# Moving the clearing of the second head-row slot to an earlier place on GpSimd, in a one-core decoder kernel

**Profiler page.** The page is one execution under the profiler, slowest core; times in us unless marked ns, Lnnn a source line. Parts: engine busy times, 40 slices in busy tenths (PEclk is TensorE's granted clock), DMA queues, the critical chain, the costliest instruction groups (busy, mean ns, idle before and its releaser), DMA issues.

```text
span 648.2 us, 21460 instructions
## 1 busy us (share of the span) xinstructions
PE 609.2 (94%) x8338; PEld 572.2 (88%) x8338; DVE 471.9 (73%) x1133; ACT 385.9 (60%) x853; POOL 369.6 (57%) x404
## 2 busy tenths in 40 slices
PE   3978998999999899899999999999999999999997
PEld 3767887777788898789999999999999999999997
DVE  7685677885576798778768776687777777777672
ACT  3754666776676775666866657565456456455432
POOL 3521389796885797783655544645545645643233
PEclk9999999998999999899999999999999999999999
DMA  8844244344556542121112211101101100100000
GB/s 240 200 109 117 65 122 127 97 122 121 139 140 209 166 139 78 47 90 49 60 42 82 75 41 34 42 18 42 42 2 40 40 16 24 40 16 1 17 18 34
DMA packets 79719, 50.27 MB, mean 78 GB/s; under 512 B 23048, under 2 KB 79632, under 8 KB 79632
## 3 DMA queue, kind: packets, MB, share of 16 engines
q1 hardware_dynamic: 79632, 49.07, 26.9%
HBM read 23.88 MB, written 12.58 MB: 56 GB/s over the span
## 4 chain that ended last, share of the span: by engine, by line
PE 65%; issue 9%; DVE 9%; SPq 6%; ACT 5%; POOL 3%; DMA 2%; POOLq 0%; DVEq 0%; ACTq 0%
PE banks L729 52%; PE banks L851 4%; PE banks L782 4%; SPq L596 3%; PE banks L869 2%; POOL f_hT_lo L2090 2%; SPq L581 2%; ACT L1290 1%; PE banks L887 1%; DMA attn_scratch<-h_wn 1%; DVE m_hT_lo L1659 1%; DMA n_v<-in_L_attn_Wv_dram 1%; PE banks L794 1%; DVE f_hs L1830 1%; ACT m_g L1290 1%
## 5 line engine op out<-in xcount | busy, mean ns | idle before, releaser
L2090 POOL TENSOR_TENSOR f_hT_lo<-f_hs,f_hT_hi 128x512 fp32r<-128x512 f32 x64 | 86.9, 1359 | 112.8 <-ACT f_hT_hi L1403 112.8
L2106 POOL TENSOR_TENSOR h_rh<-h_ms,mhalf 128x16 f32<-128x16 f32 x32 | 95.5, 2991 | 0.4
L1830 DVE SCALAR_TENSOR_TENSOR f_hs<-banks,nbic,f_h 128x256 f32<-128x256 f32 x128 | 54.6, 479 | 47.4 <-PE banks L729 47.4
L729 PE MATMUL banks<-woT_hi,f_hT_lo 128*128 128x256 f32 x256 | 74.4, 291 | 0.3 <-POOL f_hT_lo L2090 0.3
L729 PE MATMUL banks<-f_adT_hi,lbT_lo 128*128 128x256 f32 x256 | 73.7, 288 | 0.6 <-DVE f_adT_lo L1818 0.6
L729 PE MATMUL banks<-f_adT_lo,lbT_hi 128*128 128x256 f32 x256 | 72.3, 283 | 0.0
L729 PE MATMUL banks<-f_adT_hi,lbT_hi 128*128 128x256 f32 x256 | 72.3, 283 | 0.0
L729 PE MATMUL banks<-f_xT_hi,wiT_lo 128*128 128x256 f32 x256 | 71.7, 280 | 0.0
L729 PE MATMUL banks<-f_xT_lo,wiT_hi 128*128 128x256 f32 x256 | 71.5, 279 | 0.0
L729 PE MATMUL banks<-f_xT_hi,wiT_hi 128*128 128x256 f32 x256 | 71.5, 279 | 0.0
L729 PE MATMUL banks<-woT_hi,f_hT_hi 128*128 128x256 f32 x256 | 71.1, 278 | 0.0
(11 more groups left out here) (268 smaller groups left out, 1959.7 us busy)
## 6 DMA issues: line engine op xcount, KB each, us to landing
h_qk<-p_qk SPq DMA_DIRECT2D x64, 128.0 KB, 3.5
xin<-in_x_dram SPq DMA_DIRECT2D x16, 256.0 KB, 3.2
h_v<-p_v SPq DMA_DIRECT2D x128, 32.0 KB
attn_scratch<-h_wn SPq DMA_DIRECT2D x16, 256.0 KB, 2.9
m_w<-attn_scratch SPq DMA_DIRECT2D x16, 256.0 KB, 4.2
m_x<-in_x_dram SPq DMA_DIRECT2D x16, 256.0 KB, 3.4
x_scratch<-m_y SPq DMA_DIRECT2D x16, 256.0 KB, 2.5
c_x<-x_scratch SPq DMA_DIRECT2D x16, 256.0 KB, 2.7
```

The source lines that it names most:

```text
L729: ins = pe.matmul(acc, left(a), right(b), start=first and n == 0, stop=last and n == 2, skip_group_check=skip)
L1830: ins = dve.scalar_tensor_tensor(out=f_hs[:, j % 2, c * T:(c + 1) * T], in0=bank[HB[j]][:, c * T:(c + 1) * T], scalar=nbic[:, f:f + 1], in ...
L2090: pool.tensor_tensor(lo, f_hs[:, j % 2], hi.bitcast(F32), ALU.subtract).then_inc(f_hlo, 1)
L2106: pool.tensor_tensor(h_rh[:, H * i:H * i + H], h_ms[:, H * i:H * i + H], mhalf[:, 0:H], ALU.pow).then_inc(h_rhd, 1)
```

**Old kernel.**

| | before |
|---|---|
| median of 3 runs | 651.78 us (649.95 to 654.33) |
| the profiled execution | 649.95 us, span 648.2 us |
| TensorE matmuls busy | 609.2 us, 94% of the span |
| VectorE busy | 471.9 us, 73% |
| ScalarE busy | 385.9 us, 60% |
| GpSimd busy | 369.6 us, 57% |
| chain that ended last | PE 65%, issue 9%, DVE 9%, SPq 6%, ACT 5%, POOL 3%, DMA 2% |
| mean granted clock of TensorE | 0.992 |

**Computes.**

```python
x = x + attn(layernorm(x)); x = x + xattn(layernorm(x), ctx); x = x + ffn(layernorm(x))

def attn(x, Wq, Wk, Wv, lambda_params, g1, g2, g3, W1, W2):
    xn = _rms(x, g1)
    Q, K, V = (einsum('bsf,ef->bse', xn, W).reshape(b, s_len, 16, 16) for W in (Wq, Wk, Wv))
    Q1, Q2 = split(elu(Q), 2, axis=-1)
    K1, K2 = split(elu(K), 2, axis=-1)
    kv1 = einsum('bshe,bshd->bsed', K1, V) * SCALE      # over the heads of one token
    kv2 = einsum('bshe,bshd->bsed', K2, V) * SCALE
    w1 = einsum('bshe,bsed->bshd', Q1, kv1)
    w2 = einsum('bshe,bsed->bshd', Q2, kv2)
    attn = (1.0 - LAMBDA_INIT) * _rms(w1 - lmb * w2, g2)
    attn = _rms(attn.reshape(b, s_len, 256), g3) + attn
    return gelu(attn @ W1.T) @ W2.T + attn
```

**Patch.** On GpSimd the clearing of slot 1 of `h_qk` moves from behind the last `p_final` of unit 0 to a place behind `p_rstds` of unit 0, ahead of the wait for the turned weights. On SyncE the first transfer into `h_qk` waits for all five clearings instead of four, and the wait of unit 1 for the fifth goes.

```diff
-        CLEARED = 4
+        CLEARED = 5
...
                         if b == 0 and not u.has(1):
                             sp.wait_ge(s_cleared, CLEARED)
-                            apart(sp)
-                        if b == 0 and u.has(1) and not u.has(2):
-                            sp.wait_ge(s_cleared, CLEARED + 1)
                             apart(sp)
                         sp.wait_ge(p_fin, nth(u, 4, 2 * b + 2))
...
             pool.memset(head_rows[0][:, weights:], 0.0).then_inc(s_cleared, 1)
             go(0, p_rstds)
+            pool.memset(head_rows[1], 0.0).then_inc(s_cleared, 1)
             pool.wait_ge(s_turn, QKV)
             pool.memset(head_rows[0][:, 0:weights], 0.0).then_inc(s_cleared, 1)
             go(1, p_rstds)
             go(0, p_final(0), p_final(1))
             adapters_set()
             go(0, p_final(2), p_final(3))
-            pool.memset(head_rows[1], 0.0).then_inc(s_cleared, 1)
             go(2, p_rstds)
             go(1, p_final(0), p_final(1))
```

**Outcome.** The kernel now needs 0.55% more time.

| | before | after |
|---|---|---|
| median | 651.78 us (646.48 to 657.72, 15 runs) | 655.34 us (650.86 to 657.14, 15 runs) |
| ratio after to before | | 1.0055, 95% interval 1.0035 to 1.0076 |
| the profiled execution | 649.95 us, span 648.2 us | 654.88 us, span 653.2 us |
| mean granted clock of TensorE | 0.992 | 0.989 |

The kernel became slower by 0.55%, some 3.6 us. That is inside 1%, but clear of the spread of the runs, and above the range of 648.5 to 654.8 us.

The account below looks back on a forecast made before the run. VectorE's weight splits and TensorE's products bound the first 36 us, then TensorE, busy 94% of the span. Path terms summed to 0 us, contention plus or minus 0.5 us: 651.7 us, range 648.5 to 654.8, mostly run spread.

Parts of the forecast that it names:

- Taking the memset away at its old place gains nothing: GpSimd, 28.11 to 31.63 us: removing the 3.52 us memset only lengthens the 3.76 us idle time after it; gain 0.
- The second memset and GpSimd's next work have slack: GpSimd's start: next memset some 0.6 us late, ending near 13.1 us; 5.46 us idle before 17.91 us swallows the delay.
- SyncE's wait for all five clearings costs nothing: SyncE's first transfer into the rows starts at 22.7 us, over 9 us after all five clearings; nothing added.
- the contention: Memset beside unit 0's normalisation (1.04 us slack) and first weight splits (on the chain): plus or minus 0.5 us.
- The tail that I named: Start of chain: memset holds VectorE its full 3.52 us, nothing returned, about 655.3 us; slower by over 1% given 3%.

**Why the prediction was wrong.**

The change moved a 3.5 us clearing on GpSimd from 28 us to about 8 us in the execution, right behind the small computation that releases VectorE's normalisation of the first unit. I forecast 651.7 us, in a range of 648.5 to 654.8; 655.34 us was measured, ratio 1.0055 (1.0035 to 1.0076).

**The main cause.** VectorE's normalisation, a `tensor_scalar` from SBUF to SBUF, doesn't get in while a GpSimd memset runs. The first of its four instructions took 4.895 us instead of 0.41: the 3.51 us of the moved memset plus the 1.38 us of the one queued behind it. With the memset left where it was put and only that normalisation written as `scalar_tensor_tensor`, the four took 1.67 us beside it and the kernel 651.05 us against 650.31 for the kernel before, ratio 1.0004 (0.9969 to 1.0038).

This agrees with the Trainium skill, "SBUF — State Buffer", section "Who interferes with whom": VectorE in a two-port mode and GpSimd need the same pair of SBUF ports, whoever issues first has it for the whole instruction, and the other blocks entirely; `tensor_scalar` is among the instructions that can take such a mode. Here the memset starts at 7.73 us and the normalisation at 7.81, and the normalisation waits. One thing comes out otherwise than by this rule: the second memset starts at 11.18 us, after the normalisation, and still goes ahead of it, so that the hold lasts until 12.7 us and not until 11.2. The measurement decides. The same section lets a VectorE instruction with two SBUF inputs go on beside a GpSimd instruction that only writes; the `scalar_tensor_tensor` shows it, with 0.48 us each beside the memset.

**What was right.**
- *Taking the memset away at its old place gains nothing.* It had run at 28.1 to 31.6 us beside VectorE work that reads PSUM, and a split there takes 0.68 us with it and without it.
- *The second memset and GpSimd's next work have slack.* The second memset ended at 12.56 us (I said 13.1), long before GpSimd's next instruction, for which GpSimd waits 8.28 us.
- *SyncE's wait for all five clearings costs nothing.* The transfers start at 26.0 us, over 13 us after the last clearing, and the kernel with the other form of the normalisation keeps this wait at a ratio of 1.0004.

**The step that failed** is the contention. I put it at plus or minus 0.5 us, on the ground that "at the old place it ran beside other splits on the chain, so what it may cost there, it gives back here". Both halves are wrong. The cost isn't a mild slowing but a full hold, and it depends on the form of the VectorE instruction: normalisation at the new place (held), PSUM work at the old one (not held, nothing to give back). The sum that should have stood there: 4.48 us more for the four normalisations (5.86 − 1.38), less the 1.04 us that VectorE idled ahead of the weight splits, less 0.39 us because this execution reached the normalisation earlier (7.81 against 8.20): 3.05 us. The splits started 2.97 us late (13.59 against 10.62), the first projection product 2.93 us late, the first score product 3.18. Nothing later won it back: the medians lie 3.56 us apart.

**The tail that I named.** I gave as the strongest way to a slower time a hold of the full 3.52 us with nothing returned, 655.3 us. The kind is what happened. That the size is close too is luck: the hold was 4.89 us, through two memsets and not one, and 1.04 us of slack, which I had left out of this case, took part of it back. I then kept this case out of the range, which ended at 654.8.

**What the trace of before already showed.** At the start of the kernel before, a VectorE copy from SBUF to SBUF, with 512 elements per partition, ran beside another memset of `h_qk`. The timeline there:

```profile
1.83 2.23 POOL L2120 MEMSET h_qk<- 128x2560 f32 x1
...
2.19 2.15 DVE L1546 COPY blockmask<-tokmask 128x512 f32<-128x512 f32 x1
```

The copy took 2.15 us, where VectorE work on as many elements, `p_xT_lo` with PSUM input, takes 0.7 us; the memset ended at 4.06 us and the copy at 4.34. No run has this copy without the memset beside it, so this is a hint and not a measured hold. I hadn't looked at this stretch. It was the one place before the change where such a copy from SBUF to SBUF met a long memset, and it warned of a hold for the rest of the memset's length at the new place.

**What stays open.** Two kernels without the long hold were still a little slow: with the memset behind the other one 1.003 (1.0002 to 1.0058), and with half of the memset early 1.0028 (1.0004 to 1.0052), some 1 to 2 us each. The trace of the second shows 0.35 us at the first product. That of the first shows none there, but 1.23 us at the first score product: TensorE's products took 0.63 us up to the one that starts at 20.06 us, where before the change the last at that pace starts at 17.10 us and the later ones take 0.39 us. In the trace of the changed kernel the last starts at 21.16 us, 3.4 us behind the first product and not 2.3, and the second block of transposes of the feed-forward weights is 3.33 us late (22.79 us against 19.46), 0.4 us more than the first product. In the trace with the other form of the normalisation the products take 0.39 us from the second on. No run shows whether the change has a part in how long the slower pace lasts. With the clearing in eight pieces an execution with only 0.42 us of delay at the first product took 655.91 us; beyond 1.68 us at the first score product its loss wasn't placed.

**What to carry to other kernels.**

Before a GpSimd memset of some length is moved into an idle stretch, look at which VectorE instructions it will meet there, by form: a `tensor_scalar` from SBUF to SBUF stopped for its whole length here (4.895 us instead of 0.41), while work that reads PSUM (0.68 us with and without it) and `scalar_tensor_tensor` (0.48 us each) went on. A bad place is right behind the GpSimd instruction that releases such a VectorE instruction, because GpSimd, without a wait, is first (7.73 us against 7.81). Put the memset behind the next wait instead (1.003 here), or use the other form for the one instruction that is on the path (1.0004); cutting the memset into pieces did not help (1.0068 and 1.0064).

**What the runs showed of the hardware.**

- A held VectorE instruction can stay held through GpSimd instructions that follow one another without a gap: 4.895 us through two memsets (3.51 + 1.38 us), and 5.18 us through nine in one execution. In another execution of that same kernel VectorE got in after some pieces, with `p_xn` of 1.52 us and then 0.69 us, and the eight memsets took 4.36 us instead of 3.80. So it is not fixed by the program.
- The form costs little by itself: 128x256 elements took 0.40 us as `tensor_scalar` when free, and 0.48 us as `scalar_tensor_tensor`.
- The granted clock shown for the first microseconds doesn't tell TensorE's pace. Before the change, the row of 15.0 to 17.5 us shows a granted clock of 1.00, and after it that of 17.5 to 20.0 us one of 0.50 (of 2.4 GHz, so the level of 1.2 GHz):

```profile
15.00:17.50 2.50, 2.50 (x6) 1.00 1.11 298
```

```profile
17.50:20.00 2.50, 2.27 (x5) 0.50 1.15 319
```

  Yet the products in both stretches take the same 0.63 us, against 0.39 us later on. So the pace is read from the products' own durations. The column differs between these two stretches and the pace doesn't; what differs is how long the pace lasts: the last product of 0.63 us starts 2.3 us behind the first one before (17.10 us), and 3.4 us after (21.16 us).
